# Interaction tower on eight cores: left tables transposed ahead of step 11, and PSUM's eight banks shared in two halves from there on

## The chip, the cores and the metric

The kernel runs on the 8 cores of one Trainium2 chip. Each core takes 64 of the 512 rows of the batch and computes them alone; the cores exchange nothing. The metric is the device time in microseconds of the slowest core.

## The reference

```python
e = stack([tbl_f[ids[:, f]] for f in range(32)], axis=1)      # 512 x 32 x 64, float32
i, j = triu_indices(32, k=1)                                  # 496 pairs
left = einsum('bpd,pde->bpe', e[:, i, :], W)                  # W: 496 x 64 x 64
z = sum(left * e[:, j, :], axis=-1)                           # 512 x 496
h = concatenate([z, dense_ctx], axis=1)                       # 512 x 512
h = maximum(h @ W_top1 + b_top1, 0)                           # 512
h = maximum(h @ W_top2 + b_top2, 0)                           # 256
y = h @ W_top3                                                # 512 x 1
```

All in float32. For each pair of tables, one gathered row is multiplied by the pair's own 64 x 64 matrix, and the result is dotted with the other gathered row.

## The kernel before

The 128 partitions hold two halves of 64 batch rows, so each of the 16 steps k handles two tables at once. GpSimd gathers the rows of both tables of a step with one indirect DMA (L278), 16 in all, and each raises its own semaphore emb_in[k]. The weights W, 8.1 MB, come over SyncE's queue in 25 chunks (L253), at most four outstanding, and W_top1 and W_top2 behind them.

For each step, TensorE first transposes the tables (L313, four small matmuls in the trace: one "job") into one of two PSUM banks, TR = 6 and 7, in turn, and ScalarE copies the result to `left` (L500) and raises left_set. Then comes the product of the step (L343): two units, 2(k-1) and 2(k-1)+1, one for each of the step's tables, each with k slots of 64 columns against all tables of the earlier steps. A unit with up to 8 slots takes one bank of PSUM, a larger one two (steps 9 to 15, units 16 to 29). Units 30 and 31 are the pairs of tables of one step ("same", L359).

VectorE multiplies each unit out of PSUM with the gathered rows into `prod` in SBUF (L454) and raises prod_ready, which frees the unit's banks. What follows is the sum over 64 elements of each slot. It is shared between three engines by groups: group g holds the two units of step g+1 for g up to 13, and one unit each for groups 14 to 17. ScalarE sums the first few slots of a group (L506: GROUP_ACT[g] slots, an activation and a read of the accumulator each). GpSimd halves the rest twice for groups 3 to 14 and once for group 15 (L301), and VectorE adds what is left (L463), for group g after the multiplies of the group that GROUP_ADDED[g] names. The halving starts once all 16 gathers have landed.

The order on each engine is written out by hand. The places in PSUM go round a ring of six banks, RING = 6:

```python
need = -(-n // BANK_SLOTS)
if at + need > RING:
    at = 0
mine = range(at, at + need)
...
before.append(max((owner[b] for b in mine if b in owner), default=-1))
```

`before[u]` is the last unit that held a bank of unit u. A step waits on TensorE for the multiplies of before[u] and of before[u+1], for its weights and for its left table, before its first matmul; both units of a step are computed interleaved. From step 10 on, with two banks for each unit, six banks hold three units, and step k waits for the first unit of step k-1. The job of step k stands on TensorE just ahead of the product of step k-1 (place_of_jobs). ScalarE takes the copy of a job ahead of the sums of the group before.

After the units, TensorE transposes z in four blocks (L371), multiplies by W_top1 (L387, the first three blocks first, the last when all sums are there), transposes, multiplies by W_top2 (L433), and forms y (L439). ScalarE copies the first three z blocks (L511) behind the sums of group z_behind, which is 13.

Of the kernel before, what the change touches and what calls it, by code (L numbers as in the profile page):

```python
# [14 lines left out]
STEPS = TABLES // HALVES  # L15
# [5 lines left out]
BANK_SLOTS = BANK // DIM  # L21
# [3 lines left out]
ZBLOCKS = 4  # L25
ZCOLS = P // HALVES
ZSLOTS = SLOTS // ZBLOCKS
# [20 lines left out]
def units():  # L48


    out, slot = [], 0
    for k in range(1, STEPS):
        for hl in range(HALVES):
            out.append((k, hl, 0, k, slot))
            slot += k
    for n in SAME_CUTS:
        out.append((None, 0, SAME_SLOTS - (SLOTS - slot), n, slot))
        slot += n
    assert slot == SLOTS
    return out  # L60
# [24 lines left out]
    return weights, z  # L85


RING = 6


def places_of_units():

    starts, before, owner, at = [], [], {}, 0
    for u, (k, hl, t0, n, slot) in enumerate(units()):
        need = -(-n // BANK_SLOTS)
        if at + need > RING:
            at = 0
        mine = range(at, at + need)

        unused = 3 if n == BANK_SLOTS + 1 else 0  # L100
        starts.append(at * BANK_SLOTS + unused)
        before.append(max((owner[b] for b in mine if b in owner), default=-1))
        owner.update({b: u for b in mine})
        at = (at + need) % RING
    return starts, before


# [7 lines left out]
def chunk_of(slot):  # L115
    c = 0
    while slot >= sum(CHUNKS[:c + 1]):
        c += 1
    return c
# [1 line left out]

def place_of_jobs():

    first = {}
    for u, w in enumerate(units()):
        first.setdefault(w[0], u)
    return [max(0, first.get(k, first[1]) - 2) for k in range(STEPS)]

# [9 lines left out]
def groups_of(units):  # L142

    out, u = [], 0
    for g, act in enumerate(GROUP_ACT):
        size = HALVES if g < STEPS - 2 else 1
        slot, n = units[u][4], sum(unit[3] for unit in units[u:u + size])
        assert act <= units[u][3]
        out.append((u, u + size - 1, range(slot, slot + act), range(slot + act, slot + n)))
        u += size  # L150
    assert u == len(units)
    return out


def tower(nc, t, out):
    JOB_AT = place_of_jobs()
    work = units()
    U = len(work)
    starts, before = places_of_units()
    first = [next((u for u, w in enumerate(work) if w[0] == k), 0) for k in range(STEPS)]  # L160


    first_unit, last_unit, act_slots, dve_slots = zip(*groups_of(work))
    G = len(act_slots)
# [6 lines left out]
    run_order = [s for g in dve_order for s, _ in dve_runs[g]]  # L171
    dve_done = [1 + max(i for i, s in enumerate(run_order) if s < (q + 1) * ZSLOTS) for q in range(ZBLOCKS)]

    z_behind = min(g for g in range(G) if act_slots[g].start >= (ZBLOCKS - 1) * ZSLOTS) - 1

    with ExitStack() as ctx:
        def sb(name, shape, dt=FP32):
            return ctx.enter_context(nc.sbuf_tensor(name, shape, dt))

        def sem(name):  # L180
            return ctx.enter_context(nc.semaphore(name))
# [7 lines left out]
        w = sb("w", [P, SLOTS, DIM])  # L189
# [17 lines left out]
        ps = ctx.enter_context(nc.psum_tensor("ps", [P, 8, BANK], FP32))  # L207
        ps_flat = ps[:, :, :].rearrange("p a c -> p (a c)")

        TR, H1, Z, Z_LAST, H1T, H2, Y = (6, 7), (6, 7), 6, 0, (1, 3), 2, 4  # L210

        ids_in = sem("ids_in")
        small_in = sem("small_in")
# [9 lines left out]
        left_set = sem("left_set")  # L223
        product_ready = sem("product_ready")
        prod_ready = sem("prod_ready")
# [79 lines left out]
        def _(pe):  # L305
            def transpose_job(k):
                if k >= 2:

                    pe.wait_ge(left_set, k - 1)
                pe.wait_ge(emb_in[k], 16)  # L310
                for h in range(HALVES):
                    here = slice(h * ROWS, (h + 1) * ROWS)
                    last = nc.tensor.matmul(ps[here, TR[k % 2], 0:ROWS], emb[here, k, :], ident[here, here],  # L313
                                            start=True, stop=True)
                last.then_inc(transposed, 1)

            def free_banks(u):
                if before[u] >= 0:

                    pe.wait_ge(prod_ready, before[u] + 1)  # L320

            def product_step(u):


                k, _, _, n, slot = work[u]
                pe.wait_ge(w_in[chunk_of(slot + 2 * n - 1)], 16)
                free_banks(u)
                free_banks(u + 1)
                pe.wait_ge(left_set, k + 1)
                cuts = []  # L330
                for hl in range(HALVES):
                    inner = [s for s in range(1, n) if (starts[u + hl] + s) % BANK_SLOTS == 0]
                    cuts.append(list(zip([0] + inner, inner + [n])))
                for piece in range(max(len(c) for c in cuts)):
                    for hl in range(HALVES):
                        if piece >= len(cuts[hl]):
                            continue
                        s, e = cuts[hl][piece]
                        rows = slice(hl * DIM, (hl + 1) * DIM)
                        at = starts[u + hl] * DIM  # L340
                        for c in range(HALVES):
                            first_w = slot + c * n + s
                            last = nc.tensor.matmul(ps_flat[c * ROWS:(c + 1) * ROWS, at + s * DIM:at + e * DIM],  # L343
                                                    left[rows, k, :],
                                                    w[rows, first_w:first_w + e - s, :].rearrange("p s d -> p (s d)"),
                                                    start=True, stop=True)
                        if piece == len(cuts[hl]) - 1:
                            last.then_inc(product_ready, 1)
# [43 lines left out]
            for u in range(U):  # L392
                k = work[u][0]
                for n in range(STEPS):
                    if JOB_AT[n] == u:
                        transpose_job(n)
                if k is None:
                    product_same(u)
                elif u == first[k]:
                    product_step(u)  # L400


            pe.wait_ge(left_set, STEPS)
            pe.wait_ge(small_in, 64)
            for q in range(ZBLOCKS - 1):
                transpose_z(q, Z)
# [90 lines left out]
        def _(act):  # L497
            def left_out(k):
                act.wait_ge(transposed, k + 1)
                nc.scalar.copy(left[:, k, :], ps[:, TR[k % 2], 0:ROWS]).then_inc(left_set, 1)  # L500
# [13 lines left out]
            for g in range(G):  # L514
                for n in range(STEPS):
                    if first_unit[g] <= JOB_AT[n] <= last_unit[g]:
                        left_out(n)
# [57 lines left out]
```

## Time and profile before

| | |
|---|---|
| median of 3 runs | 66.4 us (66.37 to 67.06) |
| the profiled execution | 65.81 us |
| its longest span, core 4 | 64.0 us |
| spans of cores 0 to 3 | 59.4, 60.6, 61.5, 60.6 us |
| spans of cores 4 to 7 | 64.0, 63.3, 62.0, 63.4 us |
| busy on core 4: PE, DVE, ACT, POOL | 29.0, 27.0, 25.8, 36.9 us |

A span runs from the first to the last instruction of a core; the profiled execution's own time is 1.8 us longer than the longest of them. Times in all rows are microseconds from the start of the core's span, unless marked ns. PE is TensorE, PEld its weight load, DVE VectorE, ACT ScalarE, POOL GpSimd, SP SyncE. No engine is busy for more than 58% of the span, so the shares alone don't say what bounds the kernel.

### The profile page before, as it was taken

Reading aid. Unit: us, or ns where it says so; the run is one execution under the profiler, and the core shown is the slowest. Engines: PE = TensorE matmul, PEld = TensorE weight load, DVE = VectorE, ACT = ScalarE, POOL = GpSimd, SP = SyncE. Lnnn points to the kernel's source line nnn. Section 1 sums busy time; section 2 is a strip of 40 time slices with the busy share of each in tenths; the row PEclk is TensorE's granted clock in tenths of the full one; section 3 lists DMA queues with packets and bytes.
Section 4 is the critical chain, followed back from the end, with each engine's and each line's share of the span. In section 5 each row is a group of like instructions: output and inputs, shape, how many; then the busy total and the mean of one; then the engine's idle time right before and its main releaser. Section 6 shows DMA issues by size and latency. Waiting matters only on the chain.

```text
span 64.0 us, 1112 instructions; the slowest of 8 cores (59.4 to 64.0 us)
## 1 busy us (share of the span) xinstructions
PE 29.0 (45%) x344; PEld 17.7 (28%) x344; DVE 27.0 (42%) x62; ACT 25.8 (40%) x187; POOL 36.9 (58%) x50
## 2 busy tenths in 40 slices
PE   0000032542051000199997458375563793828760
PEld 0000021411050000165446225142330372724810
DVE  1000000110000000668768856969697959943420
ACT  5200011100020000378869979696784823971000
POOL 4086887788688750002978899883949499800000
PEclk9999999999999999999999999999999999999655
DMA  0698898988989999999999999920000000000000
GB/s 0 67 221 210 278 243 177 298 228 255 198 243 238 202 260 298 264 294 287 181 311 353 287 287 323 376 90 0 10 0 0 0 0 0 5 5 10 0 0 0
DMA packets 5371, 10.40 MB, mean 162 GB/s; under 512 B 1523, under 2 KB 1780, under 8 KB 5236
## 3 DMA queue, kind: packets, MB, share of 16 engines
q1 hardware_dynamic: 4852, 9.79, 54.1%
q0 software_dynamic: 512, 0.53, 5.1%
q8 instruction: 3, 0.05, 0.3%
q14 instruction: 4, 0.03, 0.1%
HBM read 10.31 MB, written 0.00 MB: 161 GB/s over the span
## 4 chain that ended last, share of the span: by engine, by line
PE 35%; another core or an unknown queue 18%; DVE 14%; DMA 11%; ACT 10%; issue 8%; POOL 0%; DVEq 0%
PE ps L343 25%; DVE prod L454 12%; ACT prod L506 9%; DMA emb<-in_tables,index 8%; PE ps L313 4%; DMA ids<-in_ids 4%; PE ps L433 3%; PE ps L371 1%; PE ps L387 1%; PE ps L439 1%; DVE z L463 1%; PE ps L419 1%; PE ps L425 1%; ACT zT L511 0%
## 5 line engine op out<-in xcount | busy, mean ns | idle before, releaser
L454 DVE TENSOR_TENSOR prod<-ps,emb 128x64 f32<-128x64 f32 (+14 forms) x30 | 19.4, 686 | 30.2 <-PE ps L343 18.5
L343 PE MATMUL ps<-w,left 64*64 64x512 f32 (+7 forms) x176 | 19.5, 547 | 17.4 <-DVE prod L454 13.6
L301 POOL TENSOR_TENSOR prod<-prod 128x160 f32<-128x160 f32 (+18 forms) x25 | 19.5, 787 | 11.4 <-DVE prod L454 10.2
L506 ACT ACTIVATE prod<-prod 128x64 f32<-128x64 f32 x84 | 20.4, 247 | 4.0 <-DVE prod L454 3.8
L278 POOL DMA_INDIRECT emb<-in_tables,index x16 | 15.3, 958 | 4.9 <-issue 4.6
L506 ACT ACTIVATION_READ_ACCUMULATOR prod<-prod 128x1 f32 x84 | 16.0, 191 | 0.0
L343 PEld LDWEIGHTS ps<-w,left 64*64 64x64 f32 x176 | 7.4, 157 | 22.1 <-issue 22.0
L500 ACT COPY left<-ps 128x64 f32<-128x64 f32 x16 | 3.3, 208 | 24.5 <-remote 14.2
L313 PE MATMUL ps<-ident,emb 64*64 64x64 f32 x64 | 6.5, 278 | 12.4 <-DMA emb<-in_tables,index 10.5
L313 PEld LDWEIGHTS ps<-ident,emb 64*64 64x64 f32 x64 | 6.3, 182 | 16.7 <-issue 14.3
L463 DVE TENSOR_REDUCE z<-prod 128x2 f32<-128x128 f32 (+14 forms) x19 | 5.7, 328 | 0.0
L387 PE MATMUL ps<-w,zT 128*64 128x128 f32 x32 | 2.2, 279 | 0.4 <-ACT zT L511 0.4
L371 PE MATMUL ps<-ident,z 64*64 64x64 f32 x16 | 1.1, 233 | 2.1 <-ACT prod L506 1.4
L433 PE MATMUL ps<-w,h1T 128*64 128x128 f32 x16 | 1.9, 402 | 0.3 <-DVE h1T L486 0.3
L387 PEld LDWEIGHTS ps<-w,zT 128*64 128x64 f32 x32 | 1.7, 136 | 0.7 <-ACT zT L511 0.7
L511 ACT COPY zT<-ps 128x192 f32<-128x192 f32 (+1 forms) x2 | 0.5, 266 | 2.8 <-PE ps L371 2.8
L433 PEld LDWEIGHTS ps<-w,h1T 128*64 128x64 f32 x16 | 1.5, 200 | 0.5 <-issue 0.5
L500 ACT ACT_TABLE_LOAD x1 | 1.3, 1283 | 0.7 <-PEq L567 0.7
L371 PEld LDWEIGHTS ps<-ident,z 64*64 64x64 f32 x16 | 0.8, 132 | 2.4 <-issue 2.4
L289 POOL COPY emb_same<-emb 64x512 f32<-64x512 f32 x2 | 1.2, 608 | 0.1
L359 PEld LDWEIGHTS ps<-w,left 64*64 64x64 f32 x32 | 1.1, 135 | 0.5 <-issue 0.5
L275 POOL TENSOR_TENSOR index<-ids 128x16 int32<-128x16 int32 x1 | 0.2, 217 | 1.7 <-DMA ids<-in_ids 1.7
(21 smaller groups left out, 7.1 us busy)
## 6 DMA issues: line engine op xcount, KB each, us to landing
w<-in_L_rec_W SPq DMA_DIRECT2D x12, 384.0 KB, 5.2
w<-in_L_rec_W SPq DMA_DIRECT2D x11, 256.0 KB, 5.3
w<-in_W_top SPq DMA_DIRECT2D x1, 1024.0 KB, 8.2
w<-in_W_top SPq DMA_DIRECT2D x1, 512.0 KB, 9.0
w<-in_L_rec_W SPq DMA_DIRECT2D x1, 320.0 KB, 5.1
emb<-in_tables,index POOLq DMA_INDIRECT x16, 7.6
w<-in_L_rec_W SPq DMA_DIRECT2D x1, 192.0 KB, 3.6
w<-in_W_top SPq DMA_DIRECT2D x1, 64.0 KB
```

The source lines that it names most:

```text
L278: nc.gpsimd.indirect_dma_start(out=emb[:, k, :], out_offset=None, in_=t["tables"], in_offset=bass.IndirectOffsetOnAxis(ap=index[:, k:k + 1 ...
L289: nc.gpsimd.tensor_copy(emb_same[here, :, :], emb[here, h:STEPS:HALVES, :]).then_inc(emb_same_ready, 1)
L301: nc.gpsimd.tensor_tensor(prod[:, s:e, 0:width], prod[:, s:e, 0:width], prod[:, s:e, width:2 * width], ALU.add).then_inc(halved, 1)
L313: last = nc.tensor.matmul(ps[here, TR[k % 2], 0:ROWS], emb[here, k, :], ident[here, here], start=True, stop=True)
L343: last = nc.tensor.matmul(ps_flat[c * ROWS:(c + 1) * ROWS, at + s * DIM:at + e * DIM], left[rows, k, :], w[rows, first_w:first_w + e - s, ...
L371: last = nc.tensor.matmul(ps[here, bank, q * ROWS:(q + 1) * ROWS], z[here, q, :], ident[here, here], start=True, stop=True)
L387: last = nc.tensor.matmul(place, zT[:, q, :], w1[:, q, cols], start=q == 0, stop=q == ZBLOCKS - 1)
L433: last = nc.tensor.matmul(place, h1T[:, q, m, :], w2[:, 2 * m + q, cols], start=False, stop=q == 1 and m == 1)
L454: nc.vector.tensor_tensor(prod[:, slot:slot + n, :], left_w, right, ALU.mult).then_inc(prod_ready, 1)
L463: nc.vector.reduce_sum(z_flat[:, zcol(s):zcol(s) + e - s], prod[:, s:e, 0:width], axis=AXIS.X).then_inc(z_dve, 1)
L500: nc.scalar.copy(left[:, k, :], ps[:, TR[k % 2], 0:ROWS]).then_inc(left_set, 1)
L506: nc.scalar.activation(prod[:, s, :], prod[:, s, :], ACT.Identity, accum_out=z_flat[:, zcol(s):zcol(s) + 1]).then_inc(z_act, 1)
```

## The change

The left tables of steps 8 to 15 are transposed earlier, two ahead of each of the products of steps 7 to 10 (JOB_STEP), so that all sixteen are done ahead of step 11. Their two banks are then used by products. Places in PSUM come from a list instead of the ring from step 9 on (PAIRS, SAME_BANKS). Steps 9 and 10 keep the banks and waits that they had. Step 11 waits for unit 17 (before: 18), step 12 for 19 (20), step 13 for 21 (22), step 14 for 23 (24), step 15 for 25 (26), the two "same" units for 26 (27). Steps from 11 on also wait for all sixteen copies (TAKES_TR). The later results move to other banks, the z transposes wait for unit 28's multiply instead of the last copy, and z_behind is 14 instead of 13.

```diff
 RING = 6
+PAIRS = [4, 0, 2, 4, 0, 6, 2, 4, 0, 6, 2, 4, 0, 6]
+SAME_BANKS = [2, 3]
+
+TAKES_TR = 11
 def places_of_units():
-    starts, before, owner, at = [], [], {}, 0
+    starts, before, owner, pairs, same = [], [], {}, iter(PAIRS), iter(SAME_BANKS)
     for u, (k, hl, t0, n, slot) in enumerate(units()):
-        need = -(-n // BANK_SLOTS)
-        if at + need > RING:
-            at = 0
-        mine = range(at, at + need)
-
+        if k is None:
+            mine = [next(same)]
+        elif n <= BANK_SLOTS:
+            mine = [u % RING]
+        else:
+            at = next(pairs)
+            mine = [at, at + 1]
         unused = 3 if n == BANK_SLOTS + 1 else 0
-        starts.append(at * BANK_SLOTS + unused)
+        starts.append(mine[0] * BANK_SLOTS + unused)
         before.append(max((owner[b] for b in mine if b in owner), default=-1))
         owner.update({b: u for b in mine})
-        at = (at + need) % RING
     return starts, before
-def place_of_jobs():
-
-    first = {}
-    for u, w in enumerate(units()):
-        first.setdefault(w[0], u)
-    return [max(0, first.get(k, first[1]) - 2) for k in range(STEPS)]
+
+JOB_STEP = [1, 1, 1, 2, 3, 4, 5, 6, 7, 7, 8, 8, 9, 9, 10, 10]
...
+    JOB_AT = [first[k] for k in JOB_STEP]
...
-    z_behind = min(g for g in range(G) if act_slots[g].start >= (ZBLOCKS - 1) * ZSLOTS) - 1
+    z_behind = G - 4
+    assert act_slots[z_behind].start >= (ZBLOCKS - 1) * ZSLOTS
...
-        TR, H1, Z, Z_LAST, H1T, H2, Y = (6, 7), (6, 7), 6, 0, (1, 3), 2, 4
+        TR, H1, Z, Z_LAST, H1T, H2, Y = (6, 7), (5, 0), 4, 1, (2, 3), 6, 7
...
-                pe.wait_ge(left_set, k + 1)
+
+                pe.wait_ge(left_set, STEPS if k >= TAKES_TR else k + 1)
...
-            pe.wait_ge(left_set, STEPS)
+            pe.wait_ge(prod_ready, first[STEPS - 1] + 1)
```

## Rows read from the trace of the kernel before

**Rows 1.** Spans and mean granted TensorE clock, by core.

```profile
core 2: 61.5 us, clock 0.788
...
core 4: 64.0 us, clock 0.966
...
core 7: 63.4 us, clock 1.000
```

**Rows 2.** Chain that ended last, core 4: start, duration, what.

```profile
14.45 11.20 another core or an unknown queue
...
34.63 1.45 ACT prod L506 x12
...
38.62 1.42 PE ps L343 x16
...
40.06 0.90 DVE prod L454
40.96 0.25 issue
...
50.01 1.84 PE ps L343 x16
...
54.23 2.89 ACT prod L506 x24
...
57.20 0.33 PE ps L371 x4
```

**Rows 3.** Timeline of DVE, core 4; in brackets the idle time before.

```profile
39.01 0.39 DVE L463 TENSOR_REDUCE z<-prod 128x5 f32<-128x80 f32 x2
40.06 1.69 DVE L454 TENSOR_TENSOR prod<-ps,emb 128x704 f32<-128x704 f32 x2 [0.66 <-PE ps L343]
...
45.62 1.96 DVE L454 TENSOR_TENSOR prod<-ps,emb 128x832 f32<-128x832 f32 x2 [0.57 <-PE ps L343]
...
48.66 2.09 DVE L454 TENSOR_TENSOR prod<-ps,emb 128x896 f32<-128x896 f32 x2 [0.46 <-PE ps L343]
...
51.88 1.16 DVE L454 TENSOR_TENSOR prod<-ps,emb 128x960 f32<-128x960 f32 x1 [0.80 <-PE ps L343]
...
55.77 0.97 DVE L463 TENSOR_REDUCE z<-prod 128x11 f32<-128x352 f32 x3
```

**Rows 4.** Timeline of POOL, core 4.

```profile
30.02 3.20 POOL L301 TENSOR_TENSOR prod<-prod 128x160 f32<-128x160 f32 x6 [6.46 <-DVE prod L454]
...
47.66 2.27 POOL L301 TENSOR_TENSOR prod<-prod 128x576 f32<-128x576 f32 x2 [0.94 <-DVE prod L454]
50.83 4.91 POOL L301 TENSOR_TENSOR prod<-prod 128x672 f32<-128x672 f32 x5 [0.90 <-DVE prod L454]
```

**Rows 5.** Timeline of PE, core 4.

```profile
33.34 0.30 PE L313 MATMUL ps<-ident,emb 64*64 64x64 f32 x4
...
36.21 1.31 PE L343 MATMUL ps<-w,left 64*64 64x512 f32 x16 [0.92 <-ACT left L500]
```

**Rows 6.** Chain that ended last, core 2.

```profile
22.83 7.81 DMA emb<-in_tables,index
...
54.42 0.33 PE ps L371 x4
```

**Rows 7.** Timeline of PE, core 2.

```profile
25.05 2.30 PE L343 MATMUL ps<-w,left 64*64 64x512 f32 x16 [0.92 <-DVE prod L454]
...
42.61 3.24 PE L343 MATMUL ps<-w,left 64*64 64x512 f32 x16 [1.09 <-DVE prod L454]
```

**Rows 8.** Timeline of PE, core 1.

```profile
45.97 3.31 PE L343 MATMUL ps<-w,left 64*64 64x512 f32 x16 [1.37 <-DVE prod L454]
```

**Rows 9.** Busy time by stretch, core 4, the last stretch.

```profile
58.00:64.00 6.00, 3.26 (x28) 2.12 (x26) 1.88 (x9) 0.00 (x0) 0.00 (x0) 0.64 0.01 3
```

**Rows 10.** Busy time by stretch, core 2, one in the products' time.

```profile
core 2: us, PE busy (x) PEld busy (x) DVE busy (x) ACT busy (x) POOL busy (x), PEclk, DMA share, GB/s
33.00:40.00 7.00, 4.79 (x29) 2.05 (x33) 4.50 (x9) 4.20 (x33) 6.48 (x11) 0.50 0.96 323
```

**Rows 11.** Timeline of SP, core 4: issue of W_top1 behind the last weights.

```profile
33.71 0.43 SPq L261 DMA_DIRECT2D w<-in_W_top  x1
```

More of the change, by code:

```diff
@@ L155, in tower @@
 def tower(nc, t, out):
-    JOB_AT = place_of_jobs()
     work = units()
```

## The prediction

> **What bounds the kernel now.** I began with the list of cores, since the time is that of the slowest [rows 1]. Cores 4 to 7 end at 62.0 to 64.0 us, cores 0 to 3 at 59.4 to 61.5, so a gain on the last four counts only down to core 2's 61.5. The 1.8 us between core 4's span and the execution's 65.81 I take as fixed, and the median of 66.4 lies 0.6 above that execution; both offsets are carried over.
>
> Next the chain that ended last on core 4 [rows 2]. In steps 11 to 15 it alternates: a product (1.42 to 1.84 us), the multiply of that step's first unit (0.90 to 1.16), 0.25 of issue, the next product. TensorE never works ahead, because a step needs banks that the first unit of the step ahead of it still holds. Before 26 us the chain shows 11.20 us put down to an unknown queue, with ScalarE and VectorE standing still. Nothing of the change touches it that I can see, and I assume that it stays.
>
> Then the timelines of the two engines beside it. VectorE is idle ahead of the first multiply of steps 11 to 15 for 0.66, 0.60, 0.57, 0.46 and 0.80 us, together 3.09 [rows 3], where four of the five stand. GpSimd halves what VectorE has multiplied and is nearly as full: ahead of groups 9 to 13 (steps 10 to 14) it is idle for 0, 0.39, 0.96, 0.94 and 0.90 us [rows 4], where the last two stand. A product that comes earlier finds GpSimd next.
>
> **Part 1, the banks.** Step 11's second unit now takes banks 6 and 7, free once the tables are transposed, and steps 11 to 15 wait for the second unit of the step two back, no longer for the first of the step just ahead. Steps 9 and 10 keep their waits, and VectorE its gaps ahead of them. A product (1.42 to 1.84) then runs beside the multiplies and sums of the step before, and the five gaps close.
>
> I work VectorE through. It is free after step 10's sums at 39.40 (39.01 + 0.39). Step 11's product can start when step 10's ends, 36.21 + 1.31 = 37.52, and ends at 38.9. By the rows, from first multiply to last sum, step 11 takes 2.10 us (40.06 to 42.16), step 12 2.28, step 13 2.58, step 14 2.42. With 0.18 of delay from part 2, step 11 begins at 39.58, step 12 at 41.68, step 13 at 43.96, step 14 at 46.54 and unit 28 at 48.96, instead of 51.88. The products keep ahead: step 12's is released by step 10's second multiply, 39.10 + 0.18 + 0.25 = 39.5, and done at 41.0; step 15's starts at 46.2 and is done at 48.0.
>
> Now GpSimd. Group 12 can start 1.96 + 0.08 after step 13 began, at 46.00, and takes 2.27: 48.27. Group 13 needs step 14's second multiply, 46.54 + 2.09 = 48.63, and starts at 48.71 instead of 50.83. The five halvings left take 4.91 [rows 4], so the last ends at 53.62. VectorE has its own work done at 48.96 + 3.87 = 52.83 and waits for it; the last three sums take 0.97 [rows 3]: 54.61. With 0.14 of issue the last transposes of z start at 54.75 instead of 57.20 [rows 2]. **Gain on core 4: 2.45 us.** Bounds: if GpSimd never bit, VectorE would end at 56.74 - 3.09 + 0.18 = 53.83, a gain of 3.23; if GpSimd lost a further 0.5, 1.95.
>
> **Part 2, the transposes.** One more table is transposed ahead of each of steps 7 to 10, and none ahead of steps 11 to 14. Four small matmuls take 0.30 us by the row, of which I take 0.18 as not overlapped by the product behind them [rows 5]. Ahead of step 7 products are late, so 0.18 goes on the path; ahead of step 10 TensorE idles 0.92 us and hides it [rows 5], and I take steps 8 and 9 as hidden too. Bound: 4 x 0.18 = 0.72 if nothing hides. The four taken from behind step 10 lay in idle time: 0. ScalarE's copies move along. Step 11 now waits for the sixteenth, which stands behind group 7's sums; those ended at 36.08 [rows 2], with two more copies ahead and two behind it is 36.5, and TensorE comes to that wait at 37.5. Cover 1.0 us, cost 0; queued behind the wait are all later products, so beyond the cover it would count in full.
>
> The moved transposes also ask for gathers sooner: step 8 for tables 10 and 11, step 9 for 12 and 13, step 10 for 14 and 15. On core 4 all had landed by 30.02, when GpSimd began [rows 4], and step 8 comes after 32: cost 0. Core 2 is different. Its last gather landed at 30.64 [rows 6], after step 10 had run at 25.05 [rows 7] and step 11 at 28.45. Gathers are 1.25 us apart, so table 13 was there at about 28.2 (an estimate, 30.64 less two of them). Step 9 then runs from 28.4 at half clock, some 2.4 us, the multiply and issue take 1.0, and step 10 starts at 31.9. From there products go back to back: 2.30, 2.62, 2.84, 3.05 and 3.24 by core 2's rows, of which the first and the last are shown, and for step 15 3.31 by core 1's [rows 7, 8]: 17.36 us, done at 49.2, where it was 49.07. With 3.87 + 0.97 of VectorE and 0.16 of issue the last transposes start at 54.2 instead of 54.42 [rows 6]. So core 2 gains 0.2 and ends at 61.3. What the banks give there, the gathers take. Core 0, with 59.4, may lose 2 us before it counts.
>
> **Part 3, the order at the end.** ScalarE's copy of the first three z blocks moves behind group 14's sums. Before, its last twelve sums (2.89 us) began at 54.23 behind that copy, though group 14's products were there at 53.04 [rows 3], and ended the chain at 57.12 [rows 2], 0.38 after VectorE. Now they start at 50.12 and end near 53.9, hidden by VectorE's 54.61. The copy comes at about 51.4, some 3 us ahead of 54.75, time enough for the first-layer matmuls behind it. This is what makes VectorE, not ScalarE, the last, and it lies within the 2.45. TensorE's new wait ahead of the z transposes ends at 50.12, before the third z block is there: 0.
>
> **The sum.** Core 4: 64.0 - 2.45 = 61.6. Its tail from the last transposes took 6.8 us, with a mean granted clock of 0.64 in the last stretch [rows 9]; core 7, at 1.000 throughout, ended 0.6 earlier [rows 1], so core 4 may also end at 61.0. Cores 5 and 7 lose the same: 60.9. Core 2 stands at 61.3. The slowest is 61.6, at best 61.3: 2.4 to 2.7 off 66.4. I take 2.5, **63.9 us**, its own range 63.0 to 64.8 by the bounds of part 1.
>
> **Rivals.** (a) *TensorE's clock.* On cores 1 and 2 products of steps 11 to 15 took 2.6 to 3.3 us at a granted clock of 0.50, 1.2 instead of 2.4 GHz [rows 7, 8, 10]. On cores 4 to 7 it stayed up. If core 4 fell to half from step 10 on, the products alone would take 17.36 us from 36.2: 53.6 instead of 51.85. Behind them come 5.35 us (51.85 to 57.20) and a tail of 7.1, as on core 2: 66.0, or 68.4 by the median. A half-clock product exceeds VectorE's 2.1 to 2.6 by some 0.5 to 0.9, so this decides from about four such steps on. Against it: before the change TensorE idled 0.9 to 1.4 us between products on core 4 with the clock at 1.00, and those gaps shrink. Chance 0.06.
> The Trainium skill, page "TensorE: Matmul & The Clock Gate", section "A second HAM failure mode: psum-queue depth-cycling", tells of a kernel that cycled through PSUM banks, whose small idle gaps made the clock swing; by that rule this rival comes true. The trace, with 1.00 through such gaps, speaks against it.
> (b) *The gaps come back under another name.* Another wait of each product (a copy on ScalarE, the order on TensorE, a transfer) is the next to end last. Weights are hardly it: all were issued before 33.71 [rows 11], and step 15 runs at 46. Left would be part 3's 0.38 less part 2's 0.18 to 0.72: 66.2 to 66.8. Chance 0.07.
> The same page, section "HAM oscillation — how this bites in real kernels", tells of a kernel to which PSUM double-buffering gave no further gain (125.5 against 126.6 us). By that rule the sum would be 66.4; the 3.09 us of VectorE's idle time speak against it.
> (c) *Late gathers set the end.* On a core at half clock each us by which the last landing comes after 30.64 goes onto the end: one us gives 62.3 and two 63.3 there, 64.7 and 65.7 by the median. Chance 0.11.
> (d) *Nothing bites:* GpSimd keeps up, no tail is at half clock and cores 0 to 3 run at the full one. 3.2 to 4.0 us: 62.4 to 63.2. Chance 0.10.
> The forecast holds 0.66.
>
> **How the numbers follow.** About 1%, 0.7 us, is what measurement can tell from no change. Faster by more (below 65.7): the forecast, (d) and most of (c), 0.86. Within 1%: (b) and the rest of (c), 0.08. Slower: (a), 0.06. For 8 in 10 the range takes in the upper part of (d) and most of (c): 62.8 to 65.3.
>
> **What would show it.** VectorE's gaps ahead of steps 11 to 15 near 0, the one ahead of step 10 kept; step 11's product directly behind step 10's; GpSimd's gaps from group 9 on at most 0.5 and its last halving at about 53.6 on core 4; the last transposes there at 54.3 to 55; core 2 near 61.3. The forecast is wrong if the gaps come back, if a product on cores 4 to 7 takes over 2.5 us, or if the early stall ends elsewhere than at 26 to 27.

## The result, and the profile after

| | before | after |
|---|---|---|
| median | 66.39 us (65.67 to 67.06, 4 runs) | 64.09 us (63.33 to 64.30, 4 runs) |
| the profiled execution | 65.81 us | 64.25 us |
| its longest span | 64.0 us, core 4 | 62.5 us, core 7 |

The ratio is 0.971 (95%: 0.963 to 0.979): 2.3 us faster, where 2.5 were forecast. Three more sets of runs, each beside the kernel before on the same chip, gave 63.66 against 66.79 us, 64.0 against 66.26 (0.966, 0.958 to 0.974) and 63.99 against 66.48 (0.963, 0.957 to 0.970). In the first of these sets the kernel before ran once in its fast state (65.42 us) and six times slower (66.66 to 67.93), so its 66.79, and any comparison with it, is the least certain.

The list of cores of the changed kernel:

```profile
core 2: 58.8 us, clock 0.869
...
core 4: 58.2 us, clock 0.971
core 5: 59.7 us, clock 0.971
...
core 7: 62.5 us, clock 0.917
```

Beside [rows 1], core 4 went from 64.0 to 58.2 us, but 2.2 us of this lie ahead of the change: the first multiply of its step 10 came at 35.38 instead of 37.54. An early stall ended 1.0 us sooner in this execution (25.52 for 26.53), outside the 26 to 27 us that the forecast had set for it, and from step 4's multiply to step 10's it took 8.3 us, where it had been 9.4. Core 7 met the stall as late as before (27.28 for 27.16) and now ends last. So I compare core 7 with itself. VectorE of core 7, after, to be laid beside [rows 3]; the idle time stands in brackets:

```profile
38.03 1.56 DVE L460 TENSOR_TENSOR prod<-ps,emb 128x640 f32<-128x640 f32 x2 [0.92 <-PE ps L349]
...
39.81 1.68 DVE L460 TENSOR_TENSOR prod<-ps,emb 128x704 f32<-128x704 f32 x2
...
44.00 1.95 DVE L460 TENSOR_TENSOR prod<-ps,emb 128x832 f32<-128x832 f32 x2
...
46.49 2.08 DVE L460 TENSOR_TENSOR prod<-ps,emb 128x896 f32<-128x896 f32 x2
...
48.81 1.15 DVE L460 TENSOR_TENSOR prod<-ps,emb 128x960 f32<-128x960 f32 x1
...
53.55 0.97 DVE L469 TENSOR_REDUCE z<-prod 128x11 f32<-128x352 f32 x3 [0.24 <-POOL prod L306]
```

The bracket ahead of step 10 (38.03) is there as before; those ahead of steps 11 to 15 are gone. The last sums, which stood without a bracket, now wait for GpSimd. On GpSimd of core 7 the idle time ahead of groups 12 and 13 fell from the 0.94 and 0.90 of [rows 4] to this:

```profile
46.02 2.31 POOL L306 TENSOR_TENSOR prod<-prod 128x576 f32<-128x576 f32 x2 [0.18 <-DVE prod L460]
48.65 4.87 POOL L306 TENSOR_TENSOR prod<-prod 128x672 f32<-128x672 f32 x5 [0.32 <-DVE prod L460]
```

TensorE of core 7:

```profile
36.70 2.49 PE L349 MATMUL ps<-w,left 64*64 64x512 f32 x32 [0.81 <-DVE prod L460]
...
46.20 1.84 PE L349 MATMUL ps<-w,left 64*64 64x512 f32 x16 [0.60 <-DVE prod L460]
47.87 1.10 PE L365 MATMUL ps<-w,left 64*64 64x64 f32 x32
50.01 0.78 PE L377 MATMUL ps<-ident,z 64*64 64x64 f32 x12 [1.05 <-DVE prod L460]
51.55 2.36 PE L393 MATMUL ps<-w,zT 128*64 128x128 f32 x24 [0.76 <-ACT zT L517]
54.67 0.48 PE L377 MATMUL ps<-ident,z 64*64 64x64 f32 x4 [0.76 <-DVE z L469]
```

The first row holds 32 matmuls: step 11's product directly behind step 10's. The last is the counterpart of 57.20 in [rows 2]; on core 7 itself it stood at 57.39, so the last z transposes come 2.72 us sooner. The chain that ended last on core 7 shows by what they are now held:

```profile
12.72 14.48 another core or an unknown queue
...
46.57 2.01 DVE prod L460 x2
48.58 0.07 issue
48.65 1.60 POOL prod L306
...
50.32 1.71 POOL prod L306 x2
...
52.62 0.90 POOL prod L306
53.55 0.98 DVE z L469 x3
...
57.81 1.99 PE ps L439 x16
```

In [rows 2] product, multiply and issue took turns up to step 15. Here VectorE works through to step 14's second multiply, then GpSimd's five halvings, then the last three sums.

Of the 2.72 us the span of core 7 kept 0.9. From the last z transposes to its end core 7 took 6.01 us before and takes 7.83 now. The stretches of the span show why (columns: PE, PEld, DVE, ACT, POOL busy with their counts, granted clock, DMA share, GB/s):

```profile
52.00:58.00 6.00, 5.12 (x40) 3.42 (x38) 2.95 (x12) 1.52 (x12) 1.43 (x3) 0.51 0.02 4
58.00:64.00 6.00, 2.15 (x18) 1.49 (x16) 0.75 (x5) 0.00 (x0) 0.00 (x0) 0.50 0.00 0
```

The granted clock is 0.5, that is 1.2 GHz, from about 52 us to the end, where it was 1.00 on this core before. So of the 3 us won among the products, 1.8 were lost again in the layers behind them.

### The profile page after: what moved, and what is told of

It is laid out like the page before. It is cut to its first block, busy times and chain, and to the rows that moved or that the text cites. A ratio compares the mean times of both kernels' runs of the same rounds, so it can differ in the third digit from the quotient of the medians.

```text
span 62.5 us, 1111 instructions; the slowest of 8 cores (58.2 to 62.5 us)
## 1 busy us (share of the span) xinstructions
PE 29.6 (47%) x344; PEld 17.9 (29%) x344; DVE 26.6 (43%) x62; ACT 25.4 (41%) x187; POOL 36.9 (59%) x50
## 4 chain that ended last, share of the span: by engine, by line
PE 25%; another core or an unknown queue 23%; DVE 21%; DMA 13%; POOL 9%; issue 4%; POOLq 1%; ACT 1%
DVE prod L460 15%; PE ps L349 13%; DMA emb<-in_tables,index 9%; POOL prod L306 7%; DVE z L469 4%; DMA ids<-in_ids 4%; PE ps L318 3%; PE ps L439 3%; POOL emb L283 2%; PE ps L393 2%; PE ps L431 1%; PE ps L425 1%; POOLq L181 1%; PE ps L377 1%
## 5 line engine op out<-in xcount | busy, mean ns | idle before, releaser
L349 PE MATMUL ps<-w,left 64*64 64x512 f32 (+7 forms) x176 | 18.3, 521 | 16.0 <-ACT left L506 12.9
L318 PE MATMUL ps<-ident,emb 64*64 64x64 f32 x64 | 5.4, 270 | 11.9 <-DMA emb<-in_tables,index 10.6
L318 PEld LDWEIGHTS ps<-ident,emb 64*64 64x64 f32 x64 | 5.1, 176 | 15.0 <-issue 12.6
L393 PE MATMUL ps<-w,zT 128*64 128x128 f32 x32 | 3.5, 385 | 0.8 <-ACT zT L517 0.8
L393 PEld LDWEIGHTS ps<-w,zT 128*64 128x64 f32 x32 | 2.7, 193 | 1.2 <-ACT zT L517 1.2
L486 DVE COPY h<-ps 128x128 f32<-128x128 f32 x2 | 0.6, 292 | 2.1 <-PE ps L393 1.9
```

Source lines behind the costliest of these rows:

```text
L393: last = nc.tensor.matmul(place, zT[:, q, :], w1[:, q, cols], start=q == 0, stop=q == ZBLOCKS - 1)
```

## The experiments

Each set ran on one chip beside the kernel before; times are medians, with lowest and highest.

**First set: which part gives the gain?** The kernel before took 66.79 us here (65.42 to 67.93). The changed kernel again, for this chip: 63.66 (63.29 to 63.96).

> The changed kernel again, on the same chip as the other runs of this set, as their measure: 63.5 to 64.5 us; ratio 0.96 to 0.98.

*The early transposes alone*, with the six-bank ring and its waits:

```diff
-    return [max(0, first.get(k, first[1]) - 2) for k in range(STEPS)]
+    return [first[k] for k in [1, 1, 1, 2, 3, 4, 5, 6, 7, 7, 8, 8, 9, 9, 10, 10]]
```

> Left as before but for the place of the sixteen transpositions (the early list alone; six banks in a ring, copy of z as before). My theory (the shared banks make the gain): VectorE's gaps of 0.5 to 0.8 us ahead of steps 11 to 15 are all there, cores 4 to 7 start the last z transposes where the kernel before did, relative to the end of their early stall, and cores 0 to 3 lose 2 to 4 us, because steps 8 to 10 wait for late gathers and the slow pace begins only then: 66.5 to 68.5 us. Rival (the early transposes themselves bring the gain, by taking small matmuls and copies out from between the products): 64 to 65 us.

Measured: 68.42 us (67.72 to 69.09). On core 4 the gaps ahead of steps 11 to 15 are all there (0.66, 0.60, 0.57, 0.45, 0.80), so this part closes none. That it came out slower than before has two sides. Over all executions the median span of cores 0 to 3 is 63.1 us, 59.2 before: the loss of 2 to 4 us that was expected there. And in the profiled execution cores 5 and 7 ended last, at 66.6 and 66.0 us, by the clock. TensorE of core 5:

```profile
38.78 2.63 PE L343 MATMUL ps<-w,left 64*64 64x512 f32 x16 [1.11 <-DVE prod L454]
42.59 2.84 PE L343 MATMUL ps<-w,left 64*64 64x512 f32 x16 [1.17 <-DVE prod L454]
46.66 1.63 PE L343 MATMUL ps<-w,left 64*64 64x512 f32 x16 [1.24 <-DVE prod L454]
```

Steps 11 and 12 ran at half clock (2.63 and 2.84 us; 1.42 and 1.52 at the full one). VectorE of the same core:

```profile
41.44 1.69 DVE L454 TENSOR_TENSOR prod<-ps,emb 128x704 f32<-128x704 f32 x2 [1.88 <-PE ps L343]
...
45.45 1.82 DVE L454 TENSOR_TENSOR prod<-ps,emb 128x768 f32<-128x768 f32 x2 [1.92 <-PE ps L343]
```

With the old waits a half-clock product goes onto the path in full: a gap of 1.9 in place of 0.6. Whether the moved transposes made the clock fall there, or it would have fallen in this set anyway, these runs don't say.

*The changed kernel with the old waits* from step 11 on, and nothing else undone (units 20 and up wait as in the ring):

```diff
-        before.append(max((owner[b] for b in mine if b in owner), default=-1))
+        held = max((owner[b] for b in mine if b in owner), default=-1)
+        before.append(max(held, min(u - 3, 27)) if u > 19 else held)
```

> The changed kernel in all (order, places in eight banks, later results) with one thing put back: from step 11 on each step waits on TensorE for the same multiply as in the kernel before (the first unit of the step just ahead). My theory (it is the wait, not the places): the five gaps on VectorE come back with 0.5 to 0.8 us each, 3.1 in all, and the time is that of the early transposes alone, 66 to 68 us. Rival (it is the places or the later results in other banks): 64 us as the changed kernel.

Measured: 67.0 us (66.73 to 67.47), 3.3 more than the changed kernel on this chip. VectorE of its core 7:

```profile
39.38 1.69 DVE L461 TENSOR_TENSOR prod<-ps,emb 128x704 f32<-128x704 f32 x2 [0.66 <-PE ps L350]
...
43.40 1.82 DVE L461 TENSOR_TENSOR prod<-ps,emb 128x768 f32<-128x768 f32 x2 [1.92 <-PE ps L350]
...
52.52 1.16 DVE L461 TENSOR_TENSOR prod<-ps,emb 128x960 f32<-128x960 f32 x1 [0.80 <-PE ps L350]
```

The gaps are back, to 0.01 us of [rows 3] but for the one behind a half-clock product. Everything else of the change is still in this kernel. From step 10's first multiply to the last z transposes its cores 4 to 6 take 19.33 us; it was 19.65 on cores 4 to 7 before, and it is 16.65 in the changed kernel. So the waits are worth 2.68 us there, and the 0.32 that is left is the z copy's, below. By the time the waits carry the whole gain. Their 3.3 us hold more than the five gaps: core 0, all of whose products ran at half clock from step 8 on, ended last with 65.0 us. The same clock costs far less without the old waits. Core 1 of the changed kernel in this set had a half-clock stretch too; TensorE, then VectorE:

```profile
32.40 5.86 PE L349 MATMUL ps<-w,left 64*64 64x512 f32 x48 [0.61 <-DVE prod L460]
```

```profile
34.83 1.56 DVE L460 TENSOR_TENSOR prod<-ps,emb 128x640 f32<-128x640 f32 x2 [2.02 <-PE ps L349]
...
37.00 1.69 DVE L460 TENSOR_TENSOR prod<-ps,emb 128x704 f32<-128x704 f32 x2 [0.30 <-PE ps L349]
```

Steps 10 to 12 run as one block; step 10, with its old wait, pays 2.02 (0.92 at full clock), step 11 only 0.30 (0.49 at most on the other cores of this execution).

*The z copy alone*, in the kernel before:

```diff
-    z_behind = min(g for g in range(G) if act_slots[g].start >= (ZBLOCKS - 1) * ZSLOTS) - 1
+    z_behind = min(g for g in range(G) if act_slots[g].start >= (ZBLOCKS - 1) * ZSLOTS)
```

> The kernel before with ScalarE's copy of the first three z blocks behind group 14's sums, nothing else. My theory: there ScalarE was the last by 0.38 us on cores 4 to 7, so 0.2 to 0.4 us faster than before, within what can be told from no change: 66.0 to 66.4 us, with VectorE the last ahead of the last z transposes. Rival (part 3 makes much of the gain): 65.5 or less.

Measured: 66.43 us (64.51 to 67.01), no difference that can be told. In the trace the last z transposes of cores 4, 6 and 7 start 0.14 us behind VectorE's last sums, where it was 0.46 before: 0.32 us won among gaps that stayed.

**Second set: what is last now, and what does the tail cost?** Before: 66.26 us (65.83 to 68.30). The changed kernel: 64.0 (63.53 to 64.33).

> The changed kernel once more, as the measure of this set on its chip: 63.3 to 64.3 us.

*One halving less, or one more, for GpSimd*, for group 14 (1 for 2) or group 15 (2 for 1):

```diff
-GROUP_HALVED = [0, 0, 0] + [2] * 11 + [2, 1, 0, 0]
+GROUP_HALVED = [0, 0, 0] + [2] * 11 + [1, 1, 0, 0]     # one less
+GROUP_HALVED = [0, 0, 0] + [2] * 11 + [2, 2, 0, 0]     # one more
```

> The changed kernel with one halving less for GpSimd: group 14 is halved once instead of twice, and VectorE adds 320 instead of 160 elements for it. My theory (after the change GpSimd's last halving sets the end, at 53.5 us on core 7): GpSimd ends 0.58 earlier (0.51 for the halving and 0.07 between), VectorE has 0.17 more but off the path, so the last z transposes start 0.5 to 0.6 us earlier on every core: 63.1 to 63.6 us, 0.4 to 0.6 below the changed kernel. Rival (VectorE's own work sets the end): 0.17 us later, 64.2.

> The changed kernel with one halving more for GpSimd: group 15 is halved twice, and VectorE adds 176 instead of 352 elements. My theory (GpSimd is the last): 0.62 more on GpSimd less 0.18 on VectorE behind it, 0.4 us later: 64.2 to 64.6 us. Rival (VectorE is the last): 0.2 us earlier.

Measured: one less 63.21 (62.67 to 63.83; ratio to before 0.954, 0.944 to 0.965), one more 63.82 (63.33 to 64.72; 0.961, 0.954 to 0.968). GpSimd of core 5 of the changed kernel, of the one with one less, of the one with one more:

```profile
37.19 12.73 POOL L306 TENSOR_TENSOR prod<-prod 128x416 f32<-128x416 f32 x13
```

```profile
37.62 12.11 POOL L306 TENSOR_TENSOR prod<-prod 128x416 f32<-128x416 f32 x12
```

```profile
38.42 13.38 POOL L306 TENSOR_TENSOR prod<-prod 128x416 f32<-128x416 f32 x14
```

No bracket splits them: from here on GpSimd never waits on this core, and each halving is 0.62 to 0.65 us of its end. By the time, one less gave 0.8 us and one more cost nothing, but the intervals of all three overlap, since the tail, below, differs from run to run by more than this. The traces of cores 0 to 3, which end last in this set, tell them apart. From step 10's first multiply to the last z transposes they take 16.65 us in the changed kernel, 16.05 with one less and 17.10 with one more: 0.60 saved and 0.45 lost, as both expectations had it. One core departs: core 1 with one less takes 16.28, for there first-layer matmuls at half clock (2.83 us for 1.53) hold TensorE until then.

*Idle matmuls ahead of the tail.* TensorE gets three more matmuls of 128x512 on data that is there, each of which counts as two in the trace: two ahead of the first z transposes, one ahead of the last. They write to banks that nothing reads.

```diff
+            pe.wait_ge(top1_in, 16)
+            pe.wait_ge(prod_ready, first[STEPS - 1])
+            for _ in range(2):
+                nc.tensor.matmul(ps[:, 5, :], ident[:, :], w1[:, 0, :], start=True, stop=True)
...
+            pe.wait_ge(prod_ready, U - 2)
+            nc.tensor.matmul(ps[:, Y, :], ident[:, :], w1[:, 0, :], start=True, stop=True)
```

> The changed kernel with three idle matmuls of 128 x 512 on TensorE that nobody reads: two behind the last products, ahead of the z transposes, and one behind the first-layer matmuls of three z blocks. In the changed kernel's profile the granted clock fell to half between 47 and 52 us on seven cores, and the tail from the last z transposes took 7.8 us on cores 1, 2, 3 and 7, and 6.1 on cores 4 to 6. My theory (the products now end 4 us earlier relative to the tail, TensorE stands idle there, and its clock falls ahead of the tail): with the idle matmuls the clock stays at 1.00, all tails take 6.0 to 6.2, and the time is 62.0 to 63.0 us. Rival (the fall has another reason, or idle matmuls hold up the tail by their 0.9 us each): 63.7 to 65 us.

Measured: 62.34 us (61.81 to 63.33; 0.942, 0.935 to 0.949), 1.7 below the changed kernel. TensorE of its core 1:

```profile
48.12 1.98 PE L412 MATMUL ps<-w,ident 128*128 128x512 f32 x4
...
52.48 1.12 PE L424 MATMUL ps<-w,ident 128*128 128x512 f32 x2
...
56.27 1.09 PE L446 MATMUL ps<-w,h1T 128*64 128x128 f32 x16 [0.33 <-DVE h1T L499]
```

The last row is the second layer: 1.09 us. The same row of the same core of the changed kernel:

```profile
57.06 1.97 PE L439 MATMUL ps<-w,h1T 128*64 128x128 f32 x16
```

The two cores in the stretch around the end of the products, first with the idle matmuls, then without:

```profile
52.00:58.00 6.00, 4.68 (x49) 2.71 (x44) 3.21 (x13) 0.97 (x7) 0.78 (x1) 1.00 0.01 4
```

```profile
52.00:58.00 6.00, 5.11 (x40) 3.42 (x38) 2.98 (x11) 0.77 (x5) 0.77 (x1) 0.50 0.02 4
```

The granted clock, third from the right, is 1.00 against 0.50; the last z transposes start at the same time (53.93 and 53.92), and what follows them takes 5.97 instead of 7.78 us. On cores 0 to 3, which set the time in this set, it is 5.95 to 5.98 instead of 7.47 to 7.78.

**Third set: put together.** Before: 66.48 us (66.12 to 67.16). The changed kernel: 63.99 (63.71 to 64.46).

> The changed kernel as the measure of this set on its chip: 63.3 to 64.3 us.

*The z copy put back*, in the changed kernel:

```diff
-    z_behind = G - 4
-    assert act_slots[z_behind].start >= (ZBLOCKS - 1) * ZSLOTS
+    z_behind = G - 5
```

> The changed kernel with ScalarE's copy of the first three z blocks ahead of group 14's sums again, as in the kernel before. My theory (with GpSimd last, part 3 lies in its shadow): ScalarE's sums end up to 1 us later, still about when VectorE's last sums do, so no difference: 63.4 to 64.2 us. Rival (part 3 is needed for the gain): ScalarE is the last ahead of the last z transposes, 0.4 to 0.6 us more, 64.2 to 64.7.

Measured: 64.0 us (63.18 to 64.14; 0.959, 0.950 to 0.967), the same as with it. The last sum of ScalarE on core 5, then VectorE's:

```profile
52.59 0.24 ACT L511 ACTIVATE prod<-prod 128x64 f32<-128x64 f32 x1
52.73 0.19 ACT L511 ACTIVATION_READ_ACCUMULATOR prod<-prod 128x1 f32 x1
```

```profile
52.47 0.97 DVE L468 TENSOR_REDUCE z<-prod 128x11 f32<-128x352 f32 x3 [0.23 <-POOL prod L305]
```

ScalarE ends at 52.92 and VectorE, held by GpSimd, at 53.44, even with the copy in its old place.

*Idle matmuls and one halving less*: the two edits above together.

> The changed kernel with both edits: three idle matmuls and one halving less. If the two costs (a tail at half clock, GpSimd last) are separate, their gains add: 1.6 of the idle matmuls and 0.5 of the halving, 61.6 to 62.2 us. If the relief only moves the end to VectorE on the slowest cores: 62.0 to 62.4, as the idle matmuls alone.

Measured: 62.09 us (61.63 to 62.19; 0.933, 0.927 to 0.939). Tails on cores 4 to 7 are 5.97 to 6.05. On the slowest core (6, span 60.4) VectorE no longer waits for GpSimd: its own sums end at 54.07, and the last z transposes start at 54.43, behind the idle matmul, which now is what they wait for. So the gains did not quite add: from step 10's first multiply to the last z transposes cores 4 to 7 take 16.28 us, not 16.05.

*Also an earlier start for GpSimd*: it waits for the gathers only ahead of its copy for group 9, and no longer ahead of the first halving.

```diff
-            for k in range(STEPS):
-                pool.wait_ge(emb_in[k], 16)
...
+                    for k in range(STEPS):
+                        pool.wait_ge(emb_in[k], 16)
```

> As e8, and GpSimd no longer waits for all sixteen gathers ahead of its first halving but only ahead of its copy of the gathered rows, before group 9. My theory: the die without the early stall, where GpSimd starts at 28 to 30 us behind the last landing and then runs without a gap, gets its halvings of groups 3 to 6 done from 24 us on and ends 0.5 to 1.5 us earlier; the die with the stall, which sets the time, starts its halvings by its products and stays: no more than 0.3 us below e8. Rival (the landing of the gathers bounds both dies through GpSimd): 1 us or more below e8.

Measured: 61.74 us (61.21 to 62.98; 0.926, 0.918 to 0.934), the lowest of all, though not told apart from the one before. GpSimd of core 1:

```profile
22.47 5.91 POOL L306 TENSOR_TENSOR prod<-prod 128x160 f32<-128x160 f32 x10
```

The halving starts right behind the last gather's issue, at 22.3 to 23.2 us on cores 0 to 3, and those cores end at 53.0 to 56.8 instead of 57.9 to 59.0, about 3 us by the medians, where 0.5 to 1.5 were expected. Cores 4 to 7 start it at 28.1 to 29.9 and end at 58.0 to 59.7. The chain of core 7 says by what they are held:

```profile
11.55 15.18 another core or an unknown queue
```

That is the early stall, a quarter of the span.

## Why the prediction held, and which steps of it did not

**The mechanism was the one named.** The five gaps went with the waits, and came back when the waits alone were put back. Step 11's product stands directly behind step 10's, the gap ahead of step 10 is kept, GpSimd's gaps are 0.18 and 0.32, and GpSimd ends last: its last halving at 53.52 on core 7, 53.62 forecast for core 4. Rival (b) is out: no other wait took the place of the gaps, and by the traces a halving less on GpSimd brought the last z transposes 0.60 us forward, one more 0.45 us back.

**The gain ahead of the z transposes was 0.38 us larger.** From step 10's first multiply to the last z transposes cores 4 to 7 took 19.65 us before; now cores 4, 5 and 7 take 16.65: 3.0, where the working gives 2.63 (2.45 and the delay of 0.18). The mis-sized term is VectorE's time for steps 11 to 14. I took each from its first multiply to the end of its last sum (2.10, 2.28, 2.58, 2.42: 9.38); step 11 starts at 39.81 and unit 28 at 48.81, so they take 9.00. On VectorE an instruction's shown end lies about 0.1 us behind the start of the one that follows it (39.81 + 1.68 = 41.49, where the sums start at 41.40). Start to start is the distance to use in a chain, not start to end.

**Part 2's delay.** From step 4's multiply to step 10's core 7 took 8.46 us instead of 8.30, which is 0.16 for the forecast 0.18; core 5 took 8.30 both times. The other copies and transposes were hidden.

**Core 2 and the gathers: wrong in size and in place.** It was to end at 61.3 with all products from step 10 on, at 31.9, at half clock; it ended at 58.8. Its last gather landed at 28.1 instead of 30.64, and its clock stayed up: steps 10 to 15 took what they take on core 7. I had read one execution's clock and landing as traits of the core. The hold itself is real where the gather is late. Core 0 of the changed kernel had its last landing at 30.67; VectorE:

```profile
29.80 1.29 DVE L460 TENSOR_TENSOR prod<-ps,emb 128x512 f32<-128x512 f32 x2 [7.38 <-PE ps L349]
```

Step 8's multiply waits until 29.80, and the core ends at 60.6 instead of 59.4. But the hold isn't what made it later. GpSimd starts when the last gather has landed and takes 21.57 us from there to its last halving (30.92 to 52.49), 21.51 before (29.74 to 51.25). On cores 1 to 3 it is 21.5 to 21.6 as well. So on the cores without the early stall the last z transposes stand behind the last landing and GpSimd's 21.6 us, with the products in its shadow, though on cores 1 and 3 steps 10 to 12 ran partly at half clock (48 matmuls in 5.8 and 6.1 us). Core 0 lost the 1.2 us by which its landing came later. Rival (c) priced it the same way, one us for one, but put the products at half clock in GpSimd's place.

**Part 3: the step was wrong.** I wrote that moving the copy is what makes VectorE, not ScalarE, the last. Alone it gave 0.32 us in the old kernel; in the changed one it gives nothing, since on core 5 ScalarE ends 0.8 us ahead of VectorE with the copy moved and still 0.5 us ahead with the copy back. GpSimd's hold on VectorE had already made it last.

**The tail: the term that was mis-sized most.** I took 6.8 us, at best 6.0; core 7 took 7.83, and the slowest cores of the other sets 6.99, 7.47 and 7.78. Rival (a) came true in a place where I had not looked for it: not among the products, but behind them. I had priced TensorE's new wait ahead of the z transposes at 0. The transposes do come early enough, but that wait leaves TensorE idle for 1.05 us where it used to go on, and the idle matmuls that fill this and the next gap give back 1.7 us of the time. The wait by itself doesn't do it. The changed kernel with the old waits of the products has this same wait too; TensorE of its core 7:

```profile
53.73 0.78 PE L378 MATMUL ps<-ident,z 64*64 64x64 f32 x12 [0.31 <-DVE prod L461]
```

There it costs 0.31 us of idle time, and the tails of its eight cores take 5.9 to 6.7 us. Only with the new waits of the products is the gap 1.05 us. With them the products also lie closer together, and step 15's ends 5.5 us ahead of GpSimd's last halving on core 7, instead of 3.9. Which of these the clock followed wasn't tried.

The Trainium skill, page "TensorE: Matmul & The Clock Gate", section "HAM oscillation — how this bites in real kernels", lays a half-speed TensorE to the idle time between bursts of matmuls, in its kernel a wait for transfers. By that rule filling the idle time should bring the clock back, and the trace agrees: 1.00 for 0.50, 5.97 for 7.78 us. The same section of the Trainium skill reports that PSUM double-buffering gave its kernel no further gain (126.6 and 125.5 us). Here the second set of banks is worth 3.3 us (67.0 and 63.66), and the measurement decides: VectorE, which empties the banks, had stood idle for TensorE for 3.09 us [rows 3].

**Why the total still came out.** The slowest span was to be 61.6 and was 61.8 to 62.5 in the four profiled executions, 0.2 to 0.9 longer. Against it, the median was to lie 0.6 above the profiled execution, as it did before the change; for the changed kernel it lies between 0.16 below and 0.1 above. That 0.6 was the scatter of one execution, not an offset to carry over. The larger gain (0.38) and the missing 0.6 paid for the longer tail (1.0 on core 7). That these cancelled is luck. The forecast had the mechanism right, but that it came within 0.2 us (63.9 for 64.09) says little of its terms, two of which were off by 0.6 and 1.0 us.

## What to carry to other kernels

Where two engines take turns over a few PSUM banks, look at the unit whose release the next product waits for; here one unit further back closed the gap, and it hid most of a half-clock product too (0.30 us of gap for 1.9). Then ask who was nearly full beside them, for the gain ends there: one halving of 0.62 us taken off GpSimd brought the last z transposes 0.60 us forward. And an engine that gets done sooner idles sooner: try something on TensorE until its last dependent layers, for here its clock in the last 8 us was worth 1.7 us, against 2.3 for the change.

## What the hardware showed beyond this

The early stall. VectorE and ScalarE of four cores of one die stand still, most of them from 13 to 20 us on, up to 25 to 27, with gathers and weights streaming in. In the runs of the result and in the first and third sets it was cores 4 to 7, in the second cores 0 to 3. VectorE of core 1 there, with the idle matmuls:

```profile
26.23 0.62 DVE L467 TENSOR_TENSOR prod<-ps,emb 128x64 f32<-128x64 f32 x3 [7.00 <-remote]
```

It met every kernel here, the one before included, and I take it to have no part in the differences between medians. But in the last experiment the median core of the other die ended at 55.4 us and that of the stalled one at 59.2, so it is likely what bounds the kernel next. Its cause wasn't tried and stays open.

TensorE's clock in the tail also varied from core to core. In the changed kernel it fell to half on all eight cores ahead of the last z transposes, between 47 and 52 us. Cores 4 to 6 were back at full at about the time these began (tails of 6.0 to 6.2 us), core 7 was not (7.83), with the same instructions and the same 1.05 us gap. A time that hangs on it scatters by as much.
